# A two-layer decoder kernel: the sums of gathered expert rows and the norm's statistics of the second attention are placed one group earlier

### Which function is being tuned?

```python
x = x + L0_attention(layernorm(x), ctx)
x = x + L0_experts(layernorm(x))      # 15 experts, the 3 best of each token, weighted, plus a shared one
x = x + L1_attention(layernorm(x), ctx)
x = x + L1_experts(layernorm(x))      # 16 experts, the 2 best of each token

def L1_attention(x, ctx):             # 16 heads of 8
    q, k, v = x @ wq + bq, ctx @ wk + bk, ctx @ wv + bv
    p = softmax(q @ k.T / sqrt(8))
    return (p @ v) @ wo + bo
```

### What does the change do?

The constant that split a group's gathers into a first pair of rows and a last one is gone, with its semaphore: all six gathers of a group count on one semaphore. In `step(g)` GpSimd now gathers for g + 4, takes the root for g + 3 and copies the slots for g + 5, where it gathered for g + 3, took the root for g + 2 and copied for g + 4. VectorE begins its step with the norm's bias for g + 2 and the sum for g + 3, both ahead of `split_low(g + 1)`, and takes the statistics of g + 3 behind `soften(g, 0)`. The wait for the preceding group's normalising moves from the statistics to the root and the bias. The x load for g + 4 is issued behind the four key copies of g + 1. The first part of the loops starts one step earlier, and the last six steps instead of four are unrolled.

```diff
@@ run_steps
         if part == 0:
-            step(Turn(BASE, 0) + -3)
-            step(Turn(BASE, 0) + -2)
+            for n in range(-4, -1):
+                step(Turn(BASE, 0) + n)
...
-        with engine.Fori(BASE + 2, BASE + AG // 2 - 2) as k:
+        with engine.Fori(BASE + 2, BASE + AG // 2 - 3) as k:
...
-        for n in range(AG - 4, AG + 2):
+        for n in range(AG - 6, AG + 2):
@@ sync
-        if part == 1 and layer:
-            keep_sum(Turn(BASE, 0))
+        first = Turn(BASE, 0)
+        if layer and part == 0:
+            for h in (first, first + 1):
+                load_x(h)
+                load_ctx(h)
+            return
+        if layer:
+            keep_sum(first)
+            keep_sum(first + 1)
+            load_x(first + 2)
         def step(g):
             if exists(g + 3):
-                load_x(g + 3)
+                if not layer:
+                    load_x(g + 3)
                 load_ctx(g + 3)
+            if exists(g + 3) and layer:
+                keep_sum(g + 3)
             if exists(g + 1):
                 spread_keys(g + 1)
+            if exists(g + 4) and layer:
+                load_x(g + 4)
             if exists(g + -2):
                 store(g + -2)
-            if exists(g + 2) and layer and part:
-                keep_sum(g + 2)
@@ vector
         def sum_parts(h):
             at_least(dve, x_loaded[h.u], h.loads(1))
-            at_least(dve, gathered[h.u], sums(h, 16 * AT * EARLY, 16 * AT * EARLY))
+            at_least(dve, gathered[h.u], sums(h, 16 * AT * KTOP, 16 * AT * KTOP))
             for k in range(KTOP):
-                if k == EARLY:
-                    dve.wait_ge(gathered_last, sums_all(h, 16 * AT * (KTOP - EARLY), 16 * AT * (KTOP - EARLY)))
...
         def layer_norm_bias(h):
             dve.wait_ge(ln_scale, h.times(1, 1))
+            at_least(dve, xn_ready, h.times(1))
...
         def layer_norm_stats(h):
             at_least(dve, x_loaded[h.u], h.loads(1))
-            at_least(dve, xn_ready, h.times(1))
+            if not layer:
+                at_least(dve, xn_ready, h.times(1))
...
         def step(g):
             if exists(g + 2) and not layer:
                 layer_norm_stats(g + 2)
+            if exists(g + 2) and layer:
+                layer_norm_bias(g + 2)
+            if exists(g + 3) and layer:
+                sum_parts(g + 3)
             if exists(g + 1):
                 split_low(g + 1)
-            if exists(g + 2) and layer:
-                sum_parts(g + 2)
-                layer_norm_stats(g + 2)
-                layer_norm_scales(g + 2)
             if exists(g):
                 soften(g, 0)
-            if exists(g + 2) and layer:
-                layer_norm_bias(g + 2)
+            if exists(g + 3) and layer:
+                layer_norm_stats(g + 3)
+                layer_norm_scales(g + 3)
@@ gpsimd
         def ln_root(h):
             pool.wait_ge(eps_added, h.times(1, 1))
+            at_least(pool, xn_ready, h.times(1))
...
         if layer and part == 0:
             pool.wait_ge(w_loaded, 16 * WEIGHTS)
             pool.wait_ge(*paged["slots"])
+            choose(Turn(BASE, 0))
             for s, v in paged["paged"]:
                 pool.wait_ge(s, v)
         def step(g):
+            if exists(g + 4) and layer:
+                gather(g + 4)
             if exists(g + 3) and layer:
-                if part == 0:
-                    choose(g + 3)
-                gather(g + 3, range(EARLY))
-            if exists(g + 2) and layer:
-                ln_root(g + 2)
-            if exists(g + 4) and layer and part:
-                choose(g + 4)
-            if exists(g + 3) and layer:
-                gather(g + 3, range(EARLY, KTOP))
+                ln_root(g + 3)
+            if exists(g + 5) and layer:
+                choose(g + 5)
```

More of the change, by code:

```diff
@@ L41 @@
 NBUCKET = 32
-EARLY = 2
 KTOP = TOPK[0]
@@ L242, in attention @@
     chosen, sum_chain, summed, biases_set = sem("chosen"), sem("sum_chain"), sem("summed"), sem("biases_set")
-    eps_added, gathered_last = sem("pool_chain"), sem("gathered_last")
+    eps_added = sem("pool_chain")
     gathered, kept = ([sem(f"{n}{u}") for u in range(2)] for n in ("gathered", "kept"))
@@ L867, in ln_root, with gather @@
             pool.wait_ge(eps_added, h.times(1, 1))
+            at_least(pool, xn_ready, h.times(1))
             nc.gpsimd.tensor_tensor(mem.rstd[:, 0:AT], mem.veps[:, 0:AT], mem.minus_half[:, 0:AT], ALU.pow)\
                 .then_inc(ln_scale, 1)
-        def gather(h, ks):
+        def gather(h):
             pool.wait_ge(chosen, sums_all(h, 1, 1))
             stand_alone(pool, mem)
-            for k in ks:
-                done = gathered[h.u] if k < EARLY else gathered_last
+            for k in range(KTOP):
                 for t in range(AT):
@@ L880, in gather @@
                         in_offset=bass.IndirectOffsetOnAxis(ap=mem.slot_now[:, h.u, col:col + 1], axis=0))\
-                        .then_inc(done, 16)
+                        .then_inc(gathered[h.u], 16)
         pool_chain = gp_chain
-        if layer and part:
-            choose(Turn(BASE, 0) + 2)
         if layer and part == 0:
```

### What does the profiler show before the change?

One profiled execution on the slowest core, in us unless ns is written; L12 is line 12 of the kernel. 1 busy time (PEld: TensorE's weight loads), 2 busy tenths in 40 slices (PEclk: granted clock), 3 DMA queues, 4 the chain that ended last, 5 costly groups with the idle time before them and its releaser, 6 DMA issues. The chain is left out here.

```text
span 1840.7 us, 42711 instructions
## 1 busy us (share of the span) xinstructions
PE 1593.3 (87%) x13077; PEld 1228.1 (67%) x13077; DVE 1278.1 (69%) x3581; ACT 1058.8 (58%) x1906; POOL 947.0 (51%) x1075
## 2 busy tenths in 40 slices
PE   7999999966666669999388888888769999999998
PEld 6889888843333335555277777777657777777776
DVE  3999999976555425544278777777768777777865
ACT  3777777743333235555266767676655656566564
POOL 4444444347777733333455555555315555565554
PEclk9999999997777779999589999999989999999999
DMA  3334333432222257777244444444420010110100
GB/s 82 95 92 101 101 94 94 120 131 83 83 79 75 83 158 211 209 211 210 88 106 121 120 110 128 105 125 115 121 84 18 18 35 18 34 34 17 34 12 24
DMA packets 173363, 173.80 MB, mean 94 GB/s; under 512 B 20912, under 2 KB 137264, under 8 KB 173008
## 3 DMA queue, kind: packets, MB, share of 16 engines
q1 hardware_dynamic: 157008, 135.10, 26.2%
q0 software_dynamic: 16256, 37.51, 7.8%
HBM read 85.24 MB, written 53.74 MB: 76 GB/s over the span
## 5 line engine op out<-in xcount | busy, mean ns | idle before, releaser
L1554 POOL TENSOR_TENSOR ff_hl<-probs,ff_hh 128x512 fp32r<-128x512 f32 x128 | 166.4, 1300 | 198.6 <-ACT ff_hh L1258 198.6
L1943 POOL DMA_INDIRECT sorted<-s_xn,s_posu x192 | 186.5, 971 | 64.5 <-issue 56.7
L878 POOL DMA_INDIRECT parts<-paged,slot_now x192 | 185.0, 964 | 54.0 <-issue 51.6
L416 PE MATMUL bank<-qk,wd 128*128 128x256 f32 x1024 | 192.7, 312 | 20.0 <-DVE qk L695 6.6
L570 ACT ACTIVATE probs<-probs 128x1024 f32<-128x1024 f32 x128 | 137.2, 1072 | 104.8 <-DVE probs L733 97.1
L442 PE MATMUL bank<-kst,qst 128*128 128x256 f32 x1024 | 164.2, 304 | 33.1 <-DVE probs L733 31.8
L416 PEld LDWEIGHTS bank<-qk,wd 128*128 128x128 f32 x1024 | 141.8, 195 | 49.7 <-ACT kstage L560 17.4
L442 PEld LDWEIGHTS bank<-kst,qst 128*128 128x128 f32 x1024 | 139.8, 194 | 45.2 <-DVE probs L733 26.6
L1252 ACT ACTIVATE probs<-bank 128x512 f32<-128x512 f32 x176 | 105.1, 597 | 89.6 <-PE bank L1124 85.8
L455 PE MATMUL bank<-ident,probs 128*128 128x128 f32 x1024 | 138.0, 279 | 14.4 <-ACT probs L570 13.7
L577 ACT COPY probsT<-bank 128x512 f32<-128x512 f32 x256 | 138.5, 597 | 8.6 <-PE bank L455 4.4
(11 more groups left out here) (261 smaller groups left out, 4434.3 us busy)
## 6 DMA issues: line engine op xcount, KB each, us to landing
kst<-kstage SPq DMA_DIRECT2D x256, 128.0 KB
p_x<-sorted SPq DMA_DIRECT2D x62, 256.0 KB, 2.7
paged<-p_y SPq DMA_DIRECT2D x62, 256.0 KB, 3.6
p_w<-in_wpage POOLq DMA_DIRECT2D x62, 194.0 KB, 3.5
ctx<-in_ctx SPq DMA_DIRECT2D x64, 128.0 KB, 2.5
x<-xnew SPq DMA_DIRECT2D x64, 128.0 KB
x<-in_x SPq DMA_DIRECT2D x32, 128.0 KB, 2.2
xres<-in_x SPq DMA_DIRECT2D x32, 128.0 KB
```

Source lines behind the costliest of these rows:

```text
L416: last = nc.tensor.matmul(out, mem.stack[:, i, part, 2 * (n % 2) + jj, :], mem.qk[:, part, i * AN:(i + 1) * AN], start=(part == 0), stop=( ...
L878: nc.gpsimd.indirect_dma_start(out=mem.parts[:, h.u, t, k, :], out_offset=None, in_=dram["paged"], in_offset=bass.IndirectOffsetOnAxis(ap= ...
L1554: nc.gpsimd.tensor_tensor(hl[b % LAG], hid[:, n], hh[b % LAG].bitcast(F32), ALU.subtract).then_inc(h_lo, 1)
L1943: nc.gpsimd.indirect_dma_start(out=dram["sorted"], in_=xn[:, g % RING, t, :], in_offset=None, out_offset=bass.IndirectOffsetOnAxis(ap=posu ...
```

### How long did it take before?

| What | Value |
|---|---|
| median of three runs | 1842.97 us |
| the profiled execution's own time | 1842.44 us |
| its span | 1840.7 us |
| mean granted TensorE clock | 0.939 of full speed |
| gathers of the second attention (GpSimd, L878), first and last start | 887.6 us, 1304.8 us |
| x loads of the second attention (1000 to 1200 us), issue to landing, min / median / max | 2.3 / 2.4 / 3.5 us |
| first multiplication (L388) waited for the first xn | 19.7 us |
| VectorE's first sums waited for gathered rows | 11.1 us in 2 waits |

### Did it help?

Faster: a run takes 2.6% less time than it did.

The changed kernel took 1795.55 us (median of four runs, 1792.66 to 1796.47) where the kernel before, beside it, took 1843.93 us. The ratio is 0.9736 with a 95% interval of 0.9714 to 0.9759: 48 us less. The profiled execution's span is 1793.4 us at a mean granted clock of 0.937, against 1840.7 us at 0.939.

The account below looks back on a forecast made before the run. The prediction held that TensorE in the second attention stands mostly for VectorE's order. 1843 less 39 for the two waits plus 6 (4 for the x load, 2 for filling) gave 1810 us, between 1797 and 1834.

Parts of the forecast that it names:

- What bounds the stage: Second attention: TensorE stands 1.9 us of each 13.47 us group, mostly for VectorE's order of sum, statistics and softmax.
- What the waits are worth: Second scores' wait for the softmax (0.93 us) and the transposes' (0.42 us) vanish: 1.35 us in 29 groups, 39 us.
- TensorE's floor: Second attention: TensorE's 11.6 us of work a group are a floor, so no gain beyond the two waits is counted.
- How much could be hidden: VectorE's sum (1.9 us) and bias (0.15 us) fit its idle 2.2 us before the low half; statistics go behind the first softmax.
- The late x load: The sum opening VectorE's step may wait for x, loaded behind four key copies, 2.4 us from issue to landing: 4 us lost.
- the named way to a slower kernel: x lands late in every group, delaying the low half and stacking products: 1.7 us a group, 1855 us with a slower start.
- The filling: Filling the pipeline costs perhaps 2 us, because the first root stands behind more gathers.

### Why the prediction held in direction and failed in size

The prediction said that the kernel would be 33 us faster, 1810 us, and not under 1797 us. It was 48 us faster, 1795.55 us.

**What bounds the stage: right.** It was said that TensorE stands for VectorE, because VectorE does the sum of gathered rows (1.9 us) and the statistics (1.1 us) between the low half and the first tile's softmax. This is the main cause of the gain. With only VectorE's order put back in the changed kernel, the time was 1842.1 us, that of the kernel before (ratio 0.9998, 0.9988 to 1.0007), although gathers, loads and sums still ran one group further ahead. With only the order changed in the kernel before, at the old distance, it was 1788.4 us (ratio 0.9706), the full gain.

**What the waits are worth: the step that failed.** The prediction priced the two waits by the idle time in the profile, 0.93 and 0.42 us, 1.35 us a group. From start to start TensorE gained 1.08 us ahead of the second scores, 0.80 us between them and the transposes, and 0.43 us ahead of the last stacking product, 2.31 us in all (2.29 us in the mean of 17 groups). For 29 groups that is 66 us where 39 were counted. A row of a matmul counts as busy until its modelled end, so a stand after it begins, in the idle column, later than the point at which the next product could have started. The stacking product ahead of the second scores counts 0.74 us, but without a stand they start 0.58 us after it; the eight score products count 1.34 us with a stand behind them, but the transposes can start 0.96 us after them. The third gain had shown only as a wait of the weight loads for the cast of the queries (5.5 us in 15 groups), which came late because the exponential did. The idle time of the weight loads ahead of the three places, 2.10 us a group, stood in the same trace and would have been close.

**TensorE's floor: wrong for the same reason.** It was said that 11.6 us of busy time a group are a floor. A group of the changed kernel takes 11.53 us, of which 10.8 count as busy, with the same instructions; the busy time of the weight loads stayed at 9.6 to 9.7 us. The Trainium skill, "Perfetto Trace Analysis", section "Identifying the Most-Contended Engine", warns against judging by matmul busy time how close TensorE is to its limit, and the trace agrees with these numbers.

**How much could be hidden: right.** VectorE's idle 2.2 us ahead of the low half did take the sum, and VectorE is 90% busy after, as was said. Both pieces need not have moved: with only the statistics back in their old place the kernel took 1795.9 us, with only the sum back 1816.0 us. The starts show that the statistics do gain some 0.35 us a group ahead of the last stacking product, and that the late x load takes nearly as much back.

**The late x load: right in kind, mis-sized.** 4 us were set against it. VectorE waits for x 16.6 us in 24 waits, and TensorE for the low half 19.5 us. From start to start the first stacking product comes 0.44 us a group later, 13 us over 29 groups; of the 0.44 us some 0.32 are the load's, and the rest stayed when the load was issued early enough from ScalarE's queue. It was the named way to a slower kernel, and a real one: with the load issued 1.6 us later in its queue each group took 2 us more, and the kernel 1855.6 us. As the change places it, the load lands just behind the point where VectorE comes to it.

**The filling: right in kind, small in the end.** The prediction set 2 us, because the first root stands behind more gathers. It does: VectorE waits 5.31 us for GpSimd's root and then makes a third sum ahead of the first low half, so the first scores start at 926.74 us where they started at 920.81 us. But by the fourth group, the faster steps have won back all but 1.4 us.

**What was luck.** The two mis-sized terms work against each other. With 66 us for the waits and the rest as it was, the sum is 1783 us; with 13 us for the late low half as well, it is 1792 us, close to what was measured. With 39 us for the waits and 13 us for the late low half it would have been 1819 us, 24 us off. So it was luck that the forecast missed by only 14 us.

### What carries over to other kernels?

Don't price a wait of TensorE by the idle column of its matmuls. In a trace of the kernel before, take the idle time of its weight loads (2.10 us a group here, where the matmuls' column showed 1.35 us and 2.29 us were gained), and once the change has run, compare start to start of groups. Nor are the matmuls' busy times a floor; the weight loads' did not move with the waits, but no run came near their 9.6 us, so it is not shown that a group can come down to them.

Where VectorE works at another group's data between a product and the softmax that the next product needs, move that work into an idle time that VectorE already has. How far ahead the data are fetched is a different question: under the old order it was worth nothing, and under the new one it gained in one place what it lost in another. When moving a further piece is worth nothing, look whether another limit takes the gain. And before moving a load later in a queue, close the ring in which the loaded tile, through other engines, sets when that queue comes to the next load.

### What did the runs show of the hardware that was not expected?

A single load issued from ScalarE's queue, 0.40 us by its own row, put ScalarE's next cast 1.05 us later (1.82 us behind the start of the normalising and not 0.77). The load is made to wait for the end of that normalising, which reads the x that it overwrites. So the cast, which otherwise begins 0.10 us before the normalising's row ends, now follows the whole chain: the load's row begins 0.39 us after that end, and the cast 0.16 us after the load's row. With one such load in each group, on the path to the last stacking product, the kernel took 14 us more than with the load in SyncE's queue.

The rows of the same eight score products count 1.34 us with a stand of TensorE behind them and 1.12 us without, and those of the weight loads kept their sum, 9.7 and 9.6 us a group.
